# Products of key features and v by single heads on column groups, in a decoder layer

### What does this kernel compute?

```python
q, k, v = (_split_heads(x @ w.T, 16) for w in (wq, wk, wv))
diff_sq = jnp.maximum(q_norm_sq + k_norm_sq - 2.0 * qk, 0.0)
denom = jnp.maximum((1.0 - q_norm_sq) * (1.0 - k_norm_sq), 1e-06)
cosh_arg = jnp.maximum(1.0 + 2.0 * diff_sq / denom, 1.0)
attn = jax.nn.softmax(-jnp.arccosh(cosh_arg), axis=-1)
out = jnp.einsum('bhqk,bhkd->bhqd', attn, v)
```

### Which lines change?

In `front_gmat` each head's 32 key features are multiplied with its own 32 columns of v, and the result goes to the 32 partitions of a column group; the four results lie one under the other in 32 columns of the bank, and VectorE reads them four times over, with the same mask. Besides: the four hidden slots ahead of the branch use whole matmuls of 128 weight columns instead of four of 32; turn 1 is copied by ScalarE instead of VectorE; in quad 55 the second bank is squared by VectorE and no longer by ScalarE; in the last exchange of the cross attention 6 pieces instead of 4 are weighed ahead.

```diff
--- before.py
+++ after.py
@@ -181,6 +181,9 @@
         def x_piece(t, i):
             return PS[:, (4, 5, 7 if t else 4)[i], :]
 
+
+        AHEAD = 6
+
         def x_place(t):
             return PS[:, 3 if t == T - 2 else 6, 0:C]
 
@@ -213,13 +216,13 @@
             return range(G) if b else range(1)
 
         def gmat_place(b, g):
-            return PS[:, 4 + g if b else (4, 6, 7, 6)[g], 0:P]
+            return PS[:, 4 + g if b else (4, 6, 7, 6)[g], 0:S]
 
         def pair_bank(q):
             return 2 + 2 * (q % 2)
 
         def second_by_scalar(q):
-            return q % 4 == 3
+            return q % 4 == 3 and q not in TURN_AT
 
         def by_vector(q):
             return sum(not second_by_scalar(i) for i in range(q))
@@ -229,7 +232,7 @@
             x_in=16, presets=2, f_stats=1, f_std=1, f_xhat=T, f_tr=TH, f_xt=TH,
             qk=TH, v=T, squares=TH, qk_out=TH, norm=TH, shrink=TH, scales=TH, v_out=T,
             nlow=1, nlowT=1, flag=1, scaled=2,
-            turned=4 * G, turn_s=2 * G, turn_v=2 * G, gmat=G, g_ready=G,
+            turned=4 * G, turn_s=2 * G + 1, turn_v=2 * G - 1, gmat=G, g_ready=G,
             scored=QUADS, squared=QUADS, z_second=by_vector(QUADS), z_pair=QUADS, z_sq_pair=QUADS,
             z_sq_second=by_vector(QUADS), rooted=QUADS, pv=QUADS,
             acc_out=HALVES, inverse=HALVES, shared=HALVES, o_ready=2 * GP - 1 + 4,
@@ -276,10 +279,14 @@
         def turn_place(n):
             return PS[:, (6, 7, 2, 3)[n % 4], :]
 
+        def turned_by_scalar(n):
+            return n == 1 or n % 2 == 0
+
         def after_turned(eng, n, b):
-            after(eng, "turn_s", (n + 1) // 2, b)
-            if n >= 2:
-                after(eng, "turn_v", n // 2, b)
+            by_scalar = sum(turned_by_scalar(i) for i in range(n))
+            after(eng, "turn_s", by_scalar, b)
+            if n > by_scalar:
+                after(eng, "turn_v", n - by_scalar, b)
 
         def pair_banks(p):
             return PS[:, 2 + 2 * (p % 2):4 + 2 * (p % 2), :]
@@ -508,7 +515,9 @@
                                    ACT.Copy).then_inc(sem["v_out"], 1)
 
             def front_turned(b):
-                for n, (w, g, half) in list(enumerate(TURNS))[0::2]:
+                for n, (w, g, half) in enumerate(TURNS):
+                    if not turned_by_scalar(n):
+                        continue
                     after(act, "turned", n + 1, b)
                     act.activation((qT, kT)[w][:, g, half * 512:(half + 1) * 512], turn_place(n), ACT.Copy
                                    ).then_inc(sem["turn_s"], 1)
@@ -728,7 +737,9 @@
                                   norms[:, :, 1, :, :].rearrange("p t g j -> p t (g j)"), -1.0, 1.0, ALU.mult, ALU.add)
 
             def front_turned(b, half):
-                for n, (w, g, _) in list(enumerate(TURNS))[half * 2 * G + 1:(half + 1) * 2 * G:2]:
+                for n, (w, g, _) in list(enumerate(TURNS))[half * 2 * G:(half + 1) * 2 * G]:
+                    if turned_by_scalar(n):
+                        continue
                     after(dve, "turned", n + 1, b)
                     dve.tensor_copy((qT, kT)[w][:, g, half * 512:(half + 1) * 512], turn_place(n)
                                     ).then_inc(sem["turn_v"], 1)
@@ -741,7 +752,9 @@
             def front_gm(b, groups):
                 for g in groups:
                     after(dve, "gmat", g + 1, b)
-                    dve.tensor_tensor(Gm[:, g, :], gmat_place(b, g), neg_block[:, :], ALU.mult
+                    dve.tensor_tensor(Gm[:, g, :].rearrange("p (j s) -> p j s", j=4),
+                                      gmat_place(b, g)[:, None, :].to_broadcast([P, 4, S]),
+                                      neg_block[:, :].rearrange("p (j s) -> p j s", j=4), ALU.mult
                                       ).then_inc(sem["g_ready"], 1)
 
             def front_end(b):
@@ -1221,10 +1234,10 @@
                     if g == 3 and b == 0:
                         after(pe, "g_ready", 2, b)
                     for t in range(T):
-                        last = pe.matmul(gmat_place(b, g),
-                                         feat[:, 1, g, t].rearrange("p j s -> p (j s)"),
-                                         v_aug[:, t, 4 * g:4 * g + 4, :].rearrange("p h s -> p (h s)"),
-                                         start=(t == 0), stop=(t == T - 1))
+                        for j in range(4):
+                            last = pe.matmul(gmat_place(b, g)[j * S:(j + 1) * S, :], feat[:, 1, g, t, j, :],
+                                             v_aug[:, t, 4 * g + j, :], start=(t == 0), stop=(t == T - 1),
+                                             skip_group_check=True)
                     last.then_inc(sem["gmat"], 1)
 
             def bias_turn(b, bank):
@@ -1255,7 +1268,7 @@
                         after(pe, "h_dve", 1, b)
                     elif f > 2:
                         after(pe, "h_act" if f % 2 else "h_dve", (f + 1) // 2, b)
-                hidden_part(b, s, hidden_place(s // 2), 4)
+                hidden_part(b, s, hidden_place(s // 2), 4 if s >= len(hidden_slots(0)) else 1)
 
             def hidden_done(b):
                 after(pe, "w2_in", PER["w2_in"], b)
@@ -1496,9 +1509,9 @@
                         x_turn(t - 1, range(1))
                     x_scores(t, range(3, 4))
                     if t == T - 1:
-                        x_weigh(t - 2, range(4, PT))
+                        x_weigh(t - 2, range(AHEAD, PT))
                     x_turn(t - 1, range(3) if t == T - 1 else range(1, 3))
-                    x_weigh(t - 1, range(4) if t == T - 2 else range(PT))
+                    x_weigh(t - 1, range(AHEAD) if t == T - 2 else range(PT))
                 after(pe, "shifted", T, b)
                 x_turn(T - 1)
                 if b + 1 < B:
```

### Where does the old version spend its time?

One profiled execution on the slowest core, in us unless ns is written; L12 is line 12 of the kernel. 1 busy time (PEld: TensorE's weight loads), 2 busy tenths in 40 slices (PEclk: granted clock), 3 DMA queues, 4 the chain that ended last, 5 costly groups with the idle time before them and its releaser, 6 DMA issues.

```text
span 1398.6 us, 23927 instructions
## 1 busy us (share of the span) xinstructions
PE 1345.8 (96%) x9744; PEld 682.8 (49%) x9744; DVE 1029.0 (74%) x1576; ACT 864.0 (62%) x900; POOL 617.8 (44%) x334
## 2 busy tenths in 40 slices
PE   7999999899999999999999999999999999999979
PEld 5672222487732233377652233368772233358737
DVE  1568999778758888777867878877868788967721
ACT  4539998633458888832448888842438888853310
POOL 1118898400148778600128867810107876930010
PEclk9999999999999999999999999999999999999989
DMA  6830000000300000010030000010040000000010
GB/s 172 270 124 1 2 1 1 2 0 1 128 12 1 2 1 16 2 46 1 6 133 1 1 2 16 2 47 0 1 138 2 1 1 16 1 17 1 1 64 30
DMA packets 38554, 44.24 MB, mean 32 GB/s; under 512 B 5633, under 2 KB 35545, under 8 KB 38425
## 3 DMA queue, kind: packets, MB, share of 16 engines
q1 hardware_dynamic: 38425, 42.48, 9.3%
HBM read 28.18 MB, written 14.29 MB: 30 GB/s over the span
## 4 chain that ended last, share of the span: by engine, by line
PE 84%; ACT 5%; issue 5%; DVE 4%; POOL 2%; DMA 0%; ACTq 0%; SPq 0%; DVEq 0%
PE PS L1301 16%; PE PS L1316 13%; PE PS L1388 10%; PE PS L1425 10%; PE PS L1269 8%; PE PS L1242 8%; PE PS L1180 4%; PE PS L1411 2%; PE PS L1312 2%; ACT arena_t L532 2%; PE PS L1329 2%; PE PS L1224 2%; ACT arena_t L540 2%; PE PS L1209 1%; PE PS L1095 1%
## 5 line engine op out<-in xcount | busy, mean ns | idle before, releaser
L416 POOL TENSOR_TENSOR arena_t<-arena_t 128x1024 f32<-128x1024 f32 x256 | 556.3, 2177 | 306.1 <-DVE arena_t L891 303.5
L540 ACT ACTIVATE arena_t<-arena_t 128x2048 f32<-128x2048 f32 x256 | 487.9, 1909 | 1.3 <-POOL arena_t L416 0.6
L891 DVE TENSOR_SCALAR arena_t<-PS 128x1024 f32<-128x1024 f32 x256 | 311.0, 1215 | 18.7 <-PE PS L1301 18.6
L1301 PE MATMUL PS<-kq 18*128 18x512 f32 x2048 | 292.6, 640 | 22.5 <-ACT arena_t L532 12.6
L532 ACT ACTIVATE arena_t<-PS 128x512 f32<-128x512 f32 (+1 forms) x256 | 181.0, 707 | 133.7 <-PE PS L1301 129.6
L1316 PE MATMUL PS<-arena_t,v_aug 128*32 128x512 f32 x2048 | 253.5, 599 | 2.8 <-ACT arena_t L540 2.8
L889 DVE TENSOR_SCALAR arena_t<-PS 128x512 f32<-128x512 f32 x192 | 131.8, 686 | 95.6 <-PE PS L1301 94.3
L1301 PEld LDWEIGHTS PS<-kq 18*128 18x128 f32 x2048 | 80.7, 183 | 210.6 <-issue 117.5
L392 POOL MEMSET arena_a<- 128x3328 f32 (+1 forms) x8 | 14.7, 1834 | 306.1 <-PE PS L1425 253.3
L1425 PE MATMUL PS<-arena_m,arena_a 128*128 128x256 f32 (+1 forms) x640 | 144.8, 380 | 0.4
L1388 PE MATMUL PS<-arena_m,x_xT 128*128 128x308 f32 x512 | 141.4, 424 | 2.5 <-DVE arena_t L957 2.5
(11 more groups left out here) (118 smaller groups left out, 1240.8 us busy)
## 6 DMA issues: line engine op xcount, KB each, us to landing
arena_m<-m_cols_dram SPq DMA_DIRECT2D x4, 1232.0 KB
arena_m<-n_rows_dram SPq DMA_DIRECT2D x4, 1152.0 KB
arena_w<-in_L_ffn_W_dram SPq DMA_DIRECT2D x4, 1024.0 KB, 8.9
arena_w<-in_L_ffn_W_dram SPq DMA_DIRECT2D x4, 896.0 KB, 5.1
m_cols_dram<-kq SPq DMA_DIRECT2D x4, 616.0 KB, 6.3
n_rows_dram<-kq SPq DMA_DIRECT2D x8, 308.0 KB
m_cols_dram<-arena_t SPq DMA_DIRECT2D x4, 616.0 KB, 6.6
n_rows_dram<-arena_t SPq DMA_DIRECT2D x8, 308.0 KB
```

The costliest lines, as they stand in the source:

```text
L416: pool.tensor_tensor(zt, zt, zt, ALU.mult).then_inc(sem["z_sq_pair"], 1)
L540: act.activation(root[:, q % NBUF, :], root[:, q % NBUF, :], ACT.Sqrt, bias=-1.0).then_inc(sem["rooted"], 1)
L891: dve.tensor_scalar(root[:, q % NBUF, 2 * QW:4 * QW], PS[:, pair_bank(q):pair_bank(q) + 2, :].rearrange("p j q -> p (j q)"), 0.0, 1.0, ALU ...
L1301: mm = pe.matmul(PS[:, bank, :], kT[j * S:j * S + NF, g, kt * P:(kt + 1) * P], qT[j * S:j * S + NF, g, qh * QW:(qh + 1) * QW], start=True, ...
```

### What were the times without the change?

| | |
|---|---|
| median of 3 runs | 1398.29 us (1398.21 to 1398.56) |
| the profiled execution, its time | 1400.48 us |
| its span | 1398.6 us |
| TensorE matmuls busy | 1345.8 us (96%) |
| VectorE, ScalarE, GpSimd busy | 1029.0, 864.0, 617.8 us |
| chain that ended last | PE 84%, ACT 5%, issue 5%, DVE 4%, POOL 2% |
| granted clock of TensorE | 0.991 of full speed |

### What was predicted before the run?

TensorE was taken to bound the kernel where the change acts. Gains of 11.7 (products), 2.1 (branch), 1.2 (turn) and 0.8 us (quad 55, pieces weighed ahead) sum to 15.8, of which 14 were kept: 1384 us, range 1375 to 1394 us.

### Did it help?

New time over old: 1.0091, so slower.

The changed kernel takes 1411.59 us (median of 4 runs, 1408.29 to 1414.88) against 1398.42 us: 1.0091 times the time before, with a 95% interval of 1.0075 to 1.0107. It is slower by 13 us; faster by 14 us was forecast. The profiled execution has a span of 1413.0 us. It is the longest of the four: two took 1414.9 and 1413.9 us at a mean granted clock of 0.976, the other two 1409.3 and 1408.3 us at 0.981.

The account below looks back on a forecast made before the run.

Parts of the forecast that it names:

- What bounds the kernel: Where the change acts, TensorE is the bound, with 84% of the chain that ended last; nothing hides the products from batch two.
- The products' own time: Products of key features and v: overlapping column groups, 512 instructions at 7 ns, bring 7.41 us a batch to 4 us.
- The rival that would have made the kernel slower: In the products: loads of 32 columns can't hide, 37 ns a pair, 9.5 us a batch, 1402 us; chance of slower 0.05.
- The step that failed: Shorter products of key features and v save 3.4 us in each of three batches, 1.5 us in the first: 11.7 us.
- The exchange at quad 55: At quad 55, the second bank's exchange between ScalarE and VectorE gives perhaps 0.1 us a batch.
- its sum of 15.8 us: All gains over the kernel, 11.7 + 2.1 + 1.2 + 0.8 us; 14 us kept, since VectorE takes on more at quad 55.
- The branch: At the jump TensorE idles 1.01 us behind 32 matmuls; eight whole ones save 0.7 us in three batches, 2.1 us.
- The turn that ScalarE takes over: At the turn, ScalarE's copy removes most of a 0.50 us wait: 0.3 us in four batches.
- The two more pieces weighed ahead in the last exchange: In the cross attention's last exchange, two more pieces weighed ahead give perhaps 0.1 us a batch.

### Why was the prediction wrong?

The kernel was forecast 14 us faster and is 13 us slower, by two losses of like size. The short products cost 10.5 us instead of gaining 11.7, since TensorE runs out of instructions in them and its clock falls to half behind the gaps. The exchange of the second bank at quad 55 costs some 11 us instead of gaining 0.4. The other three moves (the hidden slots, the turn, the last exchange) gain 8.5 us.

**What bounds the kernel.** The forecast had TensorE as the bound where the products stand, with nothing to hide them from the second batch on. That was right, and it holds of gaps as well: what TensorE stands idle there is lost.

**The products' own time, right.** It was forecast that the four column groups overlap and that the products shrink from 7.4 to about 4 us a batch. They shrank further, to 12.7 / 4 = 3.2 us. The rival that would have made the kernel slower, weight loads that can't hide behind such short matmuls, did not happen.

**The step that failed: that the saved time shortens the kernel, 3.4 us in three batches and 1.5 us in the first.** It rested on the reading that issue allows instructions at 7 ns, taken from eight weight loads that far apart. A burst of eight says nothing of the supply: the products became 512 instructions of load and matmul that are done at 10 ns a pair, where 14 were counted, and faster than their blocks come from memory. This is the main cause of the miss: TensorE stands idle for 12.9 us in the products of batches 2 to 4, which eats the saving (from the first turn to the first scores these batches take 14.82, 14.44 and 14.51 us, and 14.68 us with whole products and all the other moves; in the first batch it is 8.84 against 8.98 us), and behind the gaps its clock stands at half, for 20.5 us in the first batch, where the gap is a wait of 3.76 us for instructions behind the branch (1.99 us before), and 6.8 us in each later one, which lengthens the quads by 3.0 to 3.3 us a batch against the same kernel with whole products. With the products alone changed the kernel took 1416.2 us; with all the other moves and whole products, 1401.1 us. The gaps are as long as they are because the instructions wait behind bulk loads: with those of M and N started after the products the gap in the fourth batch fell from 3.67 to 1.20 us and the kernel from 1411.6 to 1401.7 us. The lower clock comes of the idling and not of the column groups, as far as the runs show: with whole products and TensorE held for 5.98 us in their middle it came as well, and with as many products on column groups, but longer ones, it did not come in batches 2 to 4. How short a gap is enough they do not show: with M and N later, gaps of 1.8 to 2.1 us brought it in two batches and not in a third.

**The exchange at quad 55, wrong in sign and size.** It was put at 0.1 us a batch gained. It cost some 11 us: without it, and with whole products, the kernel took 1389.95 us (0.992 times the kernel before), with it 1401.13 us (1.0014). Of its sum of 15.8 us the prediction kept 1.8 back since VectorE takes on more there, and that was the right engine, with a cost far too small: VectorE comes late to the next quad's second bank, TensorE waits 1.60 us, and behind that wait the clock is at half for 13.7 us in the first batch; 1.2 us in each later batch are lost as well, in a wait for instructions of 1.37 us near the end of the quads.

**The branch, right, but covered up.** The idle 1.01 us behind the branch was put down to the 32 matmuls ahead of it, and 0.7 us in each of three batches was forecast. With eight whole matmuls in their place the gap is gone, and without the exchange at quad 55 and with whole products the quads of the third and fourth batch take 1.0 to 1.1 us less than before. In the changed kernel those same matmuls run at the lower clock, 5.88 us instead of 3.64.

**The turn that ScalarE takes over** was put at 0.3 us a batch and gave 0.7 us (15.37 to 14.68 us from turns to scores with whole products). **The two more pieces weighed ahead in the last exchange** were put at 0.1 us a batch and show nothing: from the first scores of the cross attention to the next batch's turns it is 108.5 us before and after.

By the ratios to the kernel before the sum is: the hidden slots, the turn and the last exchange together 0.8% faster, quad 55 back to 0.1% slower, the products another 0.8% slower. The forecast had only gains in it, and no term for what a gap does to the clock.

### What carries over to other kernels?

Splitting a product into many short ones must be costed by the instructions as well: divide the time of a stretch by its blocks of some 250 instructions, look at what bulk loads are under way then, and keep long matmuls between the short ones and ahead of a branch. On an engine whose clock follows its activity, a wait can cost more than its own length (one of 1.60 us was followed by 13.7 us at half clock, while the waits of 1.37 us near the end of the later batches' quads were followed by none), so a change that gathers small waits into one, or moves work to an engine that is late there, is to be judged by the stretch behind it. When several moves are made together, take each out once: here one of the small ones cost as much as the large one.

### What did the runs show of the hardware?

- Short matmuls on different column groups follow each other fast: 128 of 32 columns, with their loads, in 1.32 us, 10 ns a pair. The Trainium skill, "TensorE: Matmul & The Clock Gate", section Wait — 56ns, not 53.3ns?, has a floor of about 25 ns from start to start however few the columns; in the kernel before, products of 8 columns on the whole array come every 26 ns (eight in 0.35 us, each 0.17 us long), which agrees; those on four groups stand far closer.
- The first instruction packet of the stretch started within 0.3 us of the end of the bulk loads in three batches, and a gap of 3.67 us became 1.20 us when 2.4 MB of these loads were started later.
- With the loads of M and N started later, the clock halved for 6.8 us behind the products in the third and fourth batch and not in the second, with gaps of 1.91, 1.81 and 2.05 us. Why is open; it was not tried.
